# Later layers' loads behind the sorted rows, first tile steps reordered, expert blocks from the middle of tile 4 to tile 7

## What was changed

Three things. SyncE asks for the weights and phases of the later layers (`W` part 3, `ROWS`, `SIN`, `FLAGS`, `IW`, `X`, together about 3.8 MB) after the sorted rows, in stages, and no longer ahead of them. In the first tile steps the router scores come ahead of the hidden layer, the ranking behind the error; VectorE clips the error of tile 0 before it plans the slots, and the rest of the plan is done in step 1. The expert blocks start at place 4 of tile 4 and end at place 3 of tile 7; the fp4 transposes leave the blocks and stand behind the folds of the memory, the three conversions of the integer weights are spread over steps 5 to 7, and GpSimd does the phases ahead of the fp4 scales.

```diff
+FIRST = 36
-        BLOCKS_AT = {(4 + k // 8, k % 8): k for k in range(NB)}
-        FP4_AT = {15: 0, 17: 1, 19: 2}
+        BLOCKS_AT = {((FIRST + k) // 8, (FIRST + k) % 8): k for k in range(NB)}
+        AFTER_LAST = ((FIRST + NB) // 8, (FIRST + NB) % 8)
...
+        xt_bank = lambda t: bank[5] if t == 1 else bank[0]
...  gradients_tensor
-            keep_busy(pe, 5, bank[7])
+            keep_busy(pe, 3, bank[7])
             feature_major(0)
             feature_major(1)
-            pe.wait_ge(act_done, done(ga, "fold"))
-            hidden(0)
-            pe.wait_ge(act_done, done(ga, "xt.1"))
-            for i in range(8):
-                m = pe.matmul(bank[6][:, 8 * i:8 * i + 8], blk(XN, i), w("router"), start=True, stop=True)
+            for half in range(2):
+                pe.wait_ge(act_done, done(ga, f"xt.{half}"))
+                for i in range(4 * half, 4 * half + 4):
+                    m = pe.matmul(bank[6][:, 8 * i:8 * i + 8], blk(XN, i), w("router"), start=True, stop=True)
             m.then_inc(pe_done, step(gp, "scores"))
+            hidden(0)
+            keep_busy(pe, 2, bank[7])
+            pe.wait_ge(dve_done, done(gd, "neg"))
             for t in steps:
-                if 1 < t + 1 < NA:
-                    feature_major(t + 1)
-                block(t, 0)
...
                 turn(bank[3], lambda i: blk(a1tok[t % 2], i)).then_inc(pe_done, step(gp, f"at.{t}"))
-                if t == 0:
-                    rank()
-                block(t, 1)
+                block(t, 0)
                 if t:
                     gradient0(t - 1, gp, f"g0.{t - 1}")
+                block(t, 1)
+                if 1 < t + 1 < NA:
+                    feature_major(t + 1)
                 block(t, 2)
...
                 m.then_inc(pe_done, step(gp, f"err.{t}"))
                 block(t, 3)
+                if t == 0:
+                    rank()
                 if t + 1 < NA:
                     hidden(t + 1)
...
-                if t == 6:
-                    last_block()
...  gradients_scalar (feature_major moves likewise)
-                if t == 3:
-                    act.wait_ge(ints_in, 16)
-                    for k in range(3):
-                        c = slice(2 * FH * k, 2 * FH * k + 2 * FH)
-                        act.activation(FW[:, c], IW[:, c], ACT.Copy).then_inc(act_done, step(ga, f"deq.{k}"))
...
+                if t == 5:
+                    act.wait_ge(ints_in, 16)
+                if t >= 5:
+                    c = slice(2 * FH * (t - 5), 2 * FH * (t - 4))
+                    act.activation(FW[:, c], IW[:, c], ACT.Copy).then_inc(act_done, step(ga, f"deq.{t - 5}"))
...  gradients_vector
             beside = [
-                (chain(router(dve, chained, 1), roots(1), normalised(2)), 16),
-                (chain(normalised(3), statistics(2)), 4),
-                (chain(roots(2), normalised(4)), 8),
-                (chain(quant_scales(dve, chained), normalised(5)), 4),
-                (normalised(6), 2),
-                (normalised(7), 2),
-                (iter(()), 0),
+                (normalised(2), 0),
+                (chain(normalised(3), router(dve, chained, 2)), 0),
+                (chain(statistics(2), roots(2)), 20),
+                (normalised(4), 4),
+                (normalised(5), 4),
+                (chain(normalised(6), quant_scales(dve, chained)), 4),
+                (chain(normalised(7), quant_exponents(dve)), 4),
                 (iter(()), 0)]
...
                 dve.wait_ge(pe_done, done(gp, f"err.{t}"))
                 dve.tensor_scalar(errtok, bank[2][:], 5.0, -5.0, ALU.min, ALU.max).then_inc(dve_done, step(gd, f"clip.{t}"))
                 block(t, 3)
-                some(work, 4)
+                if t == 0:
+                    dve.wait_ge(pe_done, done(gp, "rank"))
+                    dve.tensor_copy(RK[:], bank[6][:, 0:NT * 4 * E + E]).then_inc(dve_done, step(gd, "rank"))
+                    dve.wait_ge(dve_done, done(gd, "rank"))
+                    some(router(dve, chained, 1))
...                 (u.0 and dv.0)
+                    some(roots(1))
...  expert_blocks_tensor, expert_blocks_scalar (turn_fp4 and fp4 leave them), experts_tensor
             hidden_query(1)
+            pe.wait_ge(pool_done, done(wl, "qout"))
+            for part in range(3):
+                for c in range(3):
+                    to = bank[(0, 4, 5)[part]]
...                     (nine transposes, copied by ScalarE behind us.0 and us.1)
             memory(0)
...  prepare_gpsimd
+            pool.wait_ge(rest_in, 64)
+            then_wait(pool.tensor_scalar(kk, SIN[:], 1.0 / (2.0 * np.pi), 1.5 * 2.0 ** 23, ALU.mult, ALU.add), "k0")
...                     (k1, turns, r and clip, which stood behind "qout")
             pool.wait_ge(dve_done, done(gd, "qn"))
...  SyncE
+            tokens(1)
             sp.dma_start(TRI[:], tri_dram).then_inc(tri_in, 16)
-            tokens(1)
...
             tokens(2)
             sp.dma_start(W[:, cut(2)], pack_dram[:, cut(2)]).then_inc(moe_in, 16)
-            sp.dma_start(SIN[:], phase_dram).then_inc(rest_in, 16)
-            sp.dma_start(FLAGS[:], flags_dram).then_inc(rest_in, 16)
-            sp.dma_start(ROWS[:], rows_dram.partition_broadcast(128)).then_inc(rest_in, 16)
-            sp.dma_start(W[:, cut(3)], pack_dram[:, cut(3)]).then_inc(rest_in, 16)
-            sp.dma_start(IW[:], ints_dram).then_inc(ints_in, 16)
-            sp.dma_start(X[:], x_dram).then_inc(own_in, 16)
             sp.wait_ge(xd_clear, 16)
             sp.wait_ge(xd_out, 16 * 2 * NT * 4)
...                     (the six loads XG<-xd)
+            sp.dma_start(W[:, cut(3)], pack_dram[:, cut(3)]).then_inc(rest_in, 16)
+            sp.dma_start(ROWS[:], rows_dram.partition_broadcast(128)).then_inc(rest_in, 16)
+            sp.wait_ge(rest_in, 32)
+            sp.dma_start(SIN[:], phase_dram).then_inc(rest_in, 16)
+            sp.dma_start(FLAGS[:], flags_dram).then_inc(rest_in, 16)
+            sp.wait_ge(rest_in, 64)
+            sp.dma_start(IW[:], ints_dram).then_inc(ints_in, 16)
+            sp.wait_ge(ints_in, 16)
+            sp.dma_start(X[:], x_dram).then_inc(own_in, 16)
```

More of the change, by code:

```diff
@@ L222, in build @@
         gp = stage(START, flat(
[8 rows of a table removed]
-        ga = stage(START, flat(
[6 rows of a table removed]
[8 rows of a table added]
+        ga = stage(START, flat(
[6 rows of a table added]
         gd = stage(START, flat(
             "bn0 r0sum r0dif r0m2 r0dif2 r0var r0eps r0mean r0n1 r0n2 r0n3 r0n4 r0n5 r0n6 r0n7 r0n8 r0n9 r0n10 r0n11 "
[8 rows of a table removed]
[7 rows of a table added]
         wl = stage(START, flat(
-            "zero qv qmagic qsum qround qout k0 k1 turns0 r0 turns1 r1 turns2 r2 clip"))
+            "zero k0 k1 turns0 r0 turns1 r1 turns2 r2 clip qv qmagic qsum qround qout"))
         mp = stage(gp["end"], flat(
-            "g0.last g0k fold2 fold1 u.0 u.1 wb.0 wb.1 moe.0 cen.0 var.0 spread.0 q.0"))
+            "g0.last g0k fold2 fold1 u.0 u.1 q4.0 q4.1 q4.2 wb.0 wb.1 moe.0 cen.0 var.0 spread.0 q.0"))
         ma = stage(ga["end"], flat(
-            "gates us.0 us.1 m1.0 m1.1 m1.2 m1.3 sq.0 cens.0 high.0"))
+            "gates us.0 us.1 q4.0 q4.1 q4.2 m1.0 m1.1 m1.2 m1.3 sq.0 cens.0 high.0"))
         md = stage(gd["end"], flat(
@@ L435, in feature_major @@
                 pe.wait_ge(dve_done, done(gd, f"n.{t}"))
-                if t:
-                    pe.wait_ge(act_done, done(ga, bank0_before.get(f"xt.{t}", f"xt.{t - 1}")))
-                turn(bank[0], lambda i: blk(TOK, 4 * t + i)).then_inc(pe_done, step(gp, f"xt.{t}"))
+                if t >= 2:
+                    pe.wait_ge(act_done, done(ga, bank0_before.get(f"xt.{t}", "xt.0")))
+                turn(xt_bank(t), lambda i: blk(TOK, 4 * t + i)).then_inc(pe_done, step(gp, f"xt.{t}"))
             def hidden(t):
@@ L464, in gradient0 @@
                 m.then_inc(pe_done, step(stage_, name))
-            block, last_block = expert_blocks_tensor(pe)
+            block = expert_blocks_tensor(pe)
             gradients_tensor.last = lambda: gradient0(NA - 1, mp, "g0.last")
@@ L472, in gradients_tensor @@
             pe.matmul(bank[2][:, 0:128], w("Wk"), w("W0T"), start=True, stop=True).then_inc(pe_done, step(gp, "fold"))
-            keep_busy(pe, 5, bank[7])
             pe.wait_ge(pool_done, done(wl, "zero"))
             pe.matmul(bank[4][:, 0:384], zero128, W[:, 0:384], start=True, stop=False)
+            keep_busy(pe, 3, bank[7])
             feature_major(0)
             feature_major(1)
-            pe.wait_ge(act_done, done(ga, "fold"))
+            for half in range(2):
+                pe.wait_ge(act_done, done(ga, f"xt.{half}"))
+                for i in range(4 * half, 4 * half + 4):
+                    m = pe.matmul(bank[6][:, 8 * i:8 * i + 8], blk(XN, i), w("router"), start=True, stop=True)
+            m.then_inc(pe_done, step(gp, "scores"))
             hidden(0)
-            pe.wait_ge(act_done, done(ga, "xt.1"))
```

(95 more changed lines are left out.)

## The computation

```python
def _L0_attn_ref(x, ...):               # one gradient step of a two-layer memory, then a query
    k, v, q = x @ Wk.T, x @ Wv.T, x @ Wq.T
    pre1 = k @ W0.T;  a1 = silu(pre1);  pred = a1 @ W1.T
    err = clip(pred - v, -5, 5)
    g1 = clip(einsum('bsd,bse->de', scale * err, a1), -1, 1)
    d1 = scale * err @ W1 * silu_deriv(pre1)
    g0 = clip(einsum('bsd,bse->de', d1, k), -1, 1)
    ...                                 # W0n, W1n from g0, g1 and three gates
    return (silu(q @ W0n.T) @ W1n.T) @ Wout.T

def _L0_ffn_ref(x, w12, w3, gate_w):    # 8 experts, the best 2 of each token
    scores = einsum('btd,ed->bte', x, gate_w)
    topk_scores, topk_idx = top_k(scores, 2)
    probs = softmax(topk_scores)
    ...
    hidden = silu(h1) * h2              # h1, h2 = halves of x @ w12[e].T
    return sum over the two of prob * (hidden @ w3[e].T)
```

## Where the time went without the edit

| | |
|---|---|
| median of 3 runs | 345.96 us |
| the profiled execution | 345.87 us |
| its span on the slowest core (core 3) | 344.1 us |
| spans of the 8 cores | 327.9 to 344.1 us |
| TensorE matmul, busy | 259.1 us (75%) |
| VectorE, busy | 182.9 us (53%) |
| ScalarE, busy | 117.4 us (34%) |
| GpSimd, busy | 108.7 us (32%) |
| bytes moved | 17.11 MB |

### Its profile

The page is one execution under the profiler, slowest core; times in us unless marked ns, Lnnn a source line. Parts: engine busy times, 40 slices in busy tenths (PEclk is TensorE's granted clock), DMA queues, the critical chain, the costliest instruction groups (busy, mean ns, idle before and its releaser), DMA issues. The chain is left out here.

```text
span 344.1 us, 3634 instructions; the slowest of 8 cores (327.9 to 344.1 us)
## 1 busy us (share of the span) xinstructions
PE 259.1 (75%) x1259; PEld 190.7 (55%) x1259; DVE 182.9 (53%) x450; ACT 117.4 (34%) x215; POOL 108.7 (32%) x89
## 2 busy tenths in 40 slices
PE   2864419685997898996715869799886999749755
PEld 1764319683774765775313547695843573436643
DVE  3476405581329834232402435614599656799991
ACT  1111013142364265440201343616475235931101
POOL 3005840030007999106730100420033203375220
PEclk9966858889899999999675567879999899967978
DMA  7999925000011011011210000000000000000000
GB/s 190 291 305 321 311 73 147 2 1 0 2 31 30 2 30 32 0 43 45 56 36 2 0 1 0 0 2 0 0 0 2 0 0 0 3 0 0 0 0 30
DMA packets 9281, 17.11 MB, mean 50 GB/s; under 512 B 1072, under 2 KB 7344, under 8 KB 8624
## 3 DMA queue, kind: packets, MB, share of 16 engines
q1 hardware_dynamic: 8240, 14.79, 14.5%
q0 software_dynamic: 1024, 2.10, 2.0%
HBM read 12.56 MB, written 4.33 MB: 49 GB/s over the span
## 5 line engine op out<-in xcount | busy, mean ns | idle before, releaser
L976 DVE TENSOR_TENSOR EHID<-ES,bank 128x256 f32<-128x256 f32 x23 | 9.7, 420 | 36.9 <-ACT ES L952 23.1
L801 PE MATMUL bank<-W,XB 128*128 x46 | 25.2, 631 | 3.1 <-issue 3.1
L410 PE MATMUL bank<-W 128*128 128x256 f32 x88 | 25.8, 448 | 0.0
L1056 POOL DMA_INDIRECT xd<-TOK,SLOTS x16 | 16.1, 1003 | 28.6 <-DVE PLAN L743 24.6
L1038 POOL DMA_INDIRECT W<-yd,SLOTS x16 | 15.3, 959 | 22.2 <-DMA yd<-YS 18.1
L410 PEld LDWEIGHTS bank<-W 128*128 128x128 f32 x88 | 20.0, 234 | 4.1 <-issue 0.5
L319 PE MATMUL bank<-W,ny 128*128 128x128 f32 x80 | 13.3, 326 | 10.7 <-DVE ny L348 10.7
L818 PEld LDWEIGHTS bank<-W,EHT 128*128 128x128 f32 x92 | 12.6, 190 | 15.0 <-issue 14.9
L319 PEld LDWEIGHTS bank<-W,ny 128*128 128x128 f32 x80 | 12.1, 231 | 12.5 <-DVE ny L348 12.4
L430 PE MATMUL bank<-W,SR 128*128 128x128 f32 x64 | 11.7, 313 | 7.7 <-DVE SR L681 7.7
L1139 POOL TENSOR_TENSOR fh_low<-SR,fh_high 128x512 fp32r<-128x512 f32 x4 | 5.8, 1443 | 31.7 <-ACT fh_high L1135 31.7
(11 more groups left out here) (398 smaller groups left out, 668.8 us busy)
## 6 DMA issues: line engine op xcount, KB each, us to landing
W<-pack_dram SPq DMA_DIRECT2D x1, 3072.0 KB
W<-pack_dram SPq DMA_DIRECT2D x1, 1548.0 KB
xd<-XG SPq DMA_DIRECT2D x1, 1472.0 KB, 14.2
XG<-xd SPq DMA_DIRECT2D x5, 256.0 KB, 5.5
yd<-YS SPq DMA_DIRECT2D x5, 256.0 KB, 2.3
IW<-ints_dram SPq DMA_DIRECT2D x1, 1152.0 KB
TOK<-tok_dram SPq DMA_DIRECT2D x2, 512.0 KB, 6.7
TOK<-tok_dram SPq DMA_DIRECT2D x1, 1024.0 KB, 15.9
```

What stands on the lines that cost most here:

```text
L410: pe.matmul(to[:, 0:256], ident, W[:, 0:256], start=True, stop=True)
L801: pe.matmul(bank[6][:], blk(XB[g % 2], i), W[:, bass.ds(512 * expert(k) + w12_at, 512)], start=True, stop=True)\
L976: dve.tensor_tensor(half_of(EHID, k), half_of(ES, k), bank[6][:, 256:512], ALU.mult).then_inc(dve_done, step(gd, f"hid.{k}"))
L1056: pool.indirect_dma_start(xd, bass.IndirectOffsetOnAxis(ap=SLOTS[:, k:k + 1], axis=0), blk(TOK, k % (NT * 4)), None)\
```

## Expected

It took the bound to be a chain across engines in tile steps 0 to 3, later TensorE's own work during the expert blocks. Savings of 13.8 + 4 - 3 - 2 - 1 = about 12 us gave 333 us, range 321 to 342.

## Timing with the edit

Run time went up by 4.7%.

The kernel became slower: 364.23 us, the median of 4 runs (360.96 to 365.37), against 346.03 us of the kernel before beside it (344.07 to 347.03). The ratio is 1.0473, with a 95% interval of 1.0294 to 1.0651; it leaves out the two executions of 364.64 and 365.37 us, in which one die was over 1% slower than the other at a lower granted clock, and by the other two the loss is 16.4 us. In every execution whose cores are on record all four cores of one die end later than the four of the other, and in the profiled ones they fall behind during layer 0. Which die it is stayed the same within each set of experiments that ran beside each other, and differed between the sets.

The account below looks back on a forecast made before the run.

Parts of the forecast that it names:

- the worst case: Stalls tied to scatters return whole in step 1 or 2, and GpSimd's scaling delays the gathers some 6 us: 350 us.
- Clip ahead of the ranking: Step 0: TensorE stands 4.43 us for VectorE's clip behind the router; clipping before ranking saves most of it.
- the rest of the work that left the front of step 0: Step 0's statistics, roots and ranks no longer lie ahead of the clip and back pass: 4 us more saved.
- Fetches that wait behind bulk loads: Step 1: ScalarE's idle time, TensorE's 9.34 us wait, read as fetches behind bulk loads; later loads save most of it.
- late loads stalling a fetch again: Three steps of loads at about 50 to 65 us may stall a fetch again, costing 3 us.
- a late end that holds up the gathers: GpSimd's scaling chain, fed in step 6, ends after the last results and delays the gathers by some 6 us.
- The later end of the blocks: Expert blocks end inside step 7; the gathers have little slack, so this costs about 2 us.
- ScalarE's copies of the weight transposes: Weight transposes moved behind the expert blocks cost under 1 us.

## Review

### Why the prediction was wrong

It forecast 333 us (321 to 342), 4% faster; measured were 364.23 us, 4.7% slower by the ratio and slower even than the 350 us of the worst case that it named.

Below, "over" is the median less the median of the kernel before on the same chip; the changed kernel is 18.2 us over. One die's cores always trail the other's, and the slowest core is one of them: they are called the trailing and the leading cores. u and dv are two operations of VectorE on each tile of 512 tokens that feed the back pass.

**Main cause.** VectorE's new order in the later tile steps made most of the loss. The change put u and dv of a tile directly behind one another, ahead of the step's first expert block, and from tile 4 on it normalised a tile in the very step in which TensorE turns it ahead of the error. With only these two undone the kernel took 350.22 us: 12.1 of the 18.2 us went, 6.6 by the first and 5.5 by the second (medians of six runs each, which spread over 8 to 9 us, so the two shares are rough; the sum is clear, 344.13 to 353.26 us against 360.96 to 365.37). The mechanism shows in TensorE's waits over 0.9 us from tile 2's clip to the last expert results, on the slowest core: 10.8 us before the change (2.45 + 2.22 + 3.09 + 2.03 + 1.01), 23.6 us after it (3.93 + 4.47 + 3.93 + 3.12 + 1.00 + 1.67 + 1.07 + 4.38), 13.9 us with the two undone (3.14 + 3.47 + 3.15 + 1.68 + 1.40 + 1.08). On a leading core, which the stalls told of below do not touch, it is 10.8, 20.0 and 13.7 us. The stretch of the expert blocks, from their first Silu to their last results, shows it on all eight cores: 67.3 to 68.3 us before, 72.9 to 75.9 us after, 68.0 to 69.3 us with the first of the two undone, 67.5 to 68.8 us with both. The second brought the start of the blocks forward, on leading cores from 76 to 79 us to 71 to 72. This is the step of the prediction that failed with the largest price: its sum has no term for VectorE's order behind step 0, and reads only which work left the front of that step.

**Clip ahead of the ranking: right in size, but not kept.** The prediction put the clip's wait at 4.43 us and the rest of the work that left the front of step 0 at 4 more. The clip of tile 0 came 9 us sooner (22 and not 31 us). On the leading cores 7 to 12 us of that were still there at tile 4's clip, but the first block, tied to place 4 of that tile, then started at 76 to 79 us instead of 72 to 73, so the lead could not be spent on blocks. The wait of 4.43 us for the clip went, and one of 4.51 us came in its place for the factor of the back pass.

**"Fetches that wait behind bulk loads": wrong, and the largest step of the sum.** The 9.34 us that TensorE stood in step 1, to be saved by later loads, came back as 10.81 us, with ScalarE idle in a stretch in which the core moved 57 GB/s. With the loads requested ahead again the kernel took 361.94 us, 17.9 over against 18.2, and the stall stayed. (That run also let GpSimd's preparation of the phases start some 20 us sooner, beside VectorE, so it does not give the price of the loads alone.) On the trailing cores the idle time ended 0.7 to 3.7 us behind the issue of the last scatter before the change, and 3.3 to 4.6 us behind it after. The worst case that the prediction named had this part: a stall tied to the scatters, which returns whole. No run left out or moved the scatters, so that they cause it is not shown. The 3 us that the sum gave to late loads stalling a fetch again at about 50 to 65 us were not seen on a leading core, where every idle time of ScalarE over 1 us in that stretch is put down to TensorE.

**GpSimd's preparation: seen, but sized for the wrong effect.** The prediction feared a late end that holds up the gathers; it ended in time (165.5 us, the first gather at 173.59). What it cost was VectorE's time: u and dv of tile 7 took 3.95 and 2.92 us, not 0.69 each, beside GpSimd's operations. The Trainium skill, "SBUF — State Buffer", section "Who interferes with whom", states that a VectorE instruction with two SBUF inputs contends with a GpSimd instruction that reads SBUF, for a pair of ports that is an exclusive lock. The trace agrees: u began at 154.07 beside a GpSimd operation that had begun at 153.74 and ended at 157.74, and u ended at 158.02 us. With most of the preparation cut out, the changed kernel came down by 10.6 us, the kernel before by 5.5. The other 5 us go with the new order: with the preparation whole but one tile step earlier the kernel was still 13.9 over, with TensorE's wait of 4.41 us where it now stood, while a block put back between u and dv turned the wait of 4.38 us into 1.43 and 1.09. These 10.6 us and the 12.1 us above overlap and do not add up.

**The later end of the blocks: 2 us forecast, 0.7 to 4.4 measured.** Blocks put back to the start of tile 4 gave 4.4 us (13.8 over) and, with the preparation earlier, 3.3 us while VectorE's order was the new one, and 0.7 us once it was not. In these kernels something else then held the add to `X` that ends layer 0: on the slowest core it came 26.8 to 27.3 us behind the first gather, and 23.4 to 23.6 us in the others. In the last of them ScalarE's copies of the weight transposes, moved behind the blocks and put at under 1 us, came after 3.69 and 3.92 us of idle time ahead of that add. In the changed kernel itself they were done by 184.5 us, the add came at 197.17, and they cost nothing.

**What stays open.** With VectorE's order undone the kernel is still 6.1 us over, although its leading cores reach the add to `X` at 157 to 158 us, 3 to 4 sooner than before the change, and end at 315 to 319 us in the profiled execution, where those of the kernel before ended at 318 to 325 us beside it. The trailing cores lose more against them than before: 14 to 28 us at the add, where it was 14 to 20. That the stall of the trailing die now falls into a thinner stretch of the tile steps is an argument and was not tried.

### What to carry to other kernels

Read a reordering engine by engine: for each operation that another engine waits for, write down what now stands ahead of it in its own queue, and do not call work beside a chain free. An operation that two engines' contention can stretch from 0.7 to 4 us should not have a second such one directly behind it, nor should an operand be made in the step that uses it, when the step before has room. And when one die sets the time, check on the other whether a wait is there too before giving it a term in the sum: the 9.34 us of TensorE in step 1 stood on one die alone.

### What the runs showed of the hardware

On one die ScalarE, and at the end of the layer VectorE, stay idle although their inputs are made, while GpSimd's indirect transfers run. On the slowest core of the changed kernel TensorE's products for tile 1's Silu (L449) were done at 34.55 us, and ScalarE took them (L539) at 41.77, after 9.27 us idle, and went on (L574) at 47.63, after 5.26 more. On a core of the leading die the same two instructions run on (core 1):

```profile
35.45 0.60 ACT L539 ACTIVATE SR<-bank 128x512 f32<-128x512 f32 x1 [2.15 <-PE bank L449]
36.00 0.60 ACT L574 ACTIVATE SR<-bank 128x512 f32<-128x512 f32 x1
```

At the other end, the add to X stood 23.4 to 23.6 us behind the first of 16 gathers on cores 1 and 3 or 5 and 7 of the trailing die, alike before and after, and 13.2 to 14.2 us on the leading die of the changed kernel. What delays the trailing die, and why it was one die in some sets of runs and the other in others, the runs do not tell.

The waits came with a lower granted clock. On the slowest core of the changed kernel it was 0.66 to 0.69 of full speed from 60 to 100 us, a mean between the two levels of 1.2 and 2.4 GHz, while the slowest core before had 0.83 from 60 to 90 us. Behind TensorE's wait of 4.38 us it was 0.61 from 161 to 163 us, and the next pair of block products took 1.96 us, where pairs ahead of the wait took 1.02 to 1.12.
